# Cross attention on TensorE with block-diagonal queries of 128 rows

**Profiler page.** The page is one execution under the profiler, slowest core; times in us unless marked ns, Lnnn a source line. Parts: engine busy times, 40 slices in busy tenths (PEclk is TensorE's granted clock), DMA queues, the critical chain, the costliest instruction groups (busy, mean ns, idle before and its releaser), DMA issues.

```text
span 1138.0 us, 19322 instructions
## 1 busy us (share of the span) xinstructions
PE 908.5 (80%) x7744; PEld 798.3 (70%) x7744; DVE 589.1 (52%) x1131; ACT 332.8 (29%) x541; POOL 373.3 (33%) x219
## 2 busy tenths in 40 slices
PE   4997678886778697999956989876777887958994
PEld 4886467765666686999945868675565666758994
DVE  3765333434433153578667765654433444337886
ACT  2533123222222361543311121222223232312331
POOL 2624303235313231424034596942001020023441
PEclk9987666677665787999978999997677767568998
DMA  5202522233220211121010000015023222001210
GB/s 192 56 21 60 135 64 69 61 81 101 89 61 21 79 47 37 38 75 38 1 33 1 1 1 0 19 34 133 18 57 89 64 68 55 9 28 42 55 41 29
DMA packets 34804, 59.87 MB, mean 53 GB/s; under 512 B 5297, under 2 KB 27729, under 8 KB 33605
## 3 DMA queue, kind: packets, MB, share of 16 engines
q1 hardware_dynamic: 34186, 56.12, 17.2%
q10 hardware_dynamic: 542, 2.68, 0.7%
HBM read 35.16 MB, written 0.82 MB: 32 GB/s over the span
## 4 chain that ended last, share of the span: by engine, by line
PE 59%; DVE 17%; issue 7%; ACT 5%; DMA 5%; POOL 3%; SPq 3%; DVEq 0%; POOLq 0%; ACTq 0%
PE PB L1429 33%; PE PB L1632 5%; PE PB L1596 5%; PE PB L1647 4%; DMA k<-ksL 3%; PE PB L1874 3%; SPq L277 2%; PE PB L1625 2%; PE PB L1855 2%; ACT xp L760 2%; DVE xmx L1139 1%; DVE xn L954 1%; DVE kg L1309 1%; DVE ksL L1039 1%; PE PB L1655 1%
## 5 line engine op out<-in xcount | busy, mean ns | idle before, releaser
L1596 PE MATMUL PB<-k,q 32*100 32x362 f32 x256 | 97.2, 533 | 89.3 <-DMA k<-ksL 51.4
L1596 PEld LDWEIGHTS PB<-k,q 32*100 32x100 f32 x256 | 41.6, 216 | 121.8 <-DMA k<-ksL 54.1
L1136 DVE CUSTOM_DVE_ANT_0 masked<-PB,pen 100x361 f32<-100x361 f32 x128 | 64.7, 532 | 111.9 <-PE PB L1596 111.9
L760 ACT ACTIVATE xp<-PB 128x1600 f32<-128x1600 f32 (+1 forms) x48 | 71.8, 1497 | 161.3 <-PE PB L1632 161.3
L1139 DVE TENSOR_REDUCE xmx<-PB 100x1 fp32r<-100x361 f32 x128 | 63.8, 529 | 73.6 <-PE PB L1596 72.7
L1632 PE MATMUL PB<-q,k 32*128 32x100 f32 (+1 forms) x1536 | 91.6, 352 | 1.6 <-DMA q<-xmr 1.3
L1632 PEld LDWEIGHTS PB<-q,k 32*128 32x128 f32 (+1 forms) x1536 | 88.6, 274 | 3.6 <-issue 2.3
L1241 DVE TENSOR_TENSOR hL<-h,hH 128x400 fp32r<-128x400 f32 x64 | 63.3, 1003 | 22.9 <-ACT hH L840 22.9
L429 POOL TENSOR_TENSOR cL<-craw,cH 128x768 fp32r<-128x768 f32 x16 | 28.9, 1807 | 136.9 <-ACT cH L651 136.9
L556 POOL TENSOR_TENSOR vp<-a1v,rows 100x4096 f32<-100x4096 f32 x8 | 68.5, 8557 | 2.1 <-ACT a1v L869 2.1
L1647 PE MATMUL PB<-xp,xv 128*32 128x100 f32 (+1 forms) x1536 | 67.3, 345 | 0.1
(11 more groups left out here) (287 smaller groups left out, 2518.0 us busy)
## 6 DMA issues: line engine op xcount, KB each, us to landing
k<-ksH SPq DMA_DIRECT2D x64, 181.0 KB, 3.1
f0raw<-we_dram SPq DMA_DIRECT2D x8, 1024.0 KB, 4.9
craw<-ctxT_dram SPq DMA_DIRECT2D x16, 384.0 KB, 4.0
k<-ksL SPq DMA_DIRECT2D x32, 181.0 KB, 3.2
f1raw<-wf_dram SPq DMA_DIRECT2D x12, 384.0 KB, 3.2
mrows<-mask_dram SPq DMA_DIRECT2D x32, 142.2 KB
q<-qstH SPq DMA_DIRECT2D x32, 100.0 KB, 2.6
wraw<-wx_dram SPq DMA_DIRECT2D x5, 512.0 KB, 3.7
```

What stands on the lines that cost most here:

```text
L760: nc.scalar.activation(xa["p"][0:CHUNK[c], c].rearrange("p j g q -> p j (g q)"), PB[0:CHUNK[c], 2:6, 0:2 * ST], ACT.Exp).then_inc(sem("x_e ...
L1136: ins = nc.vector.tensor_tensor_reduce(xa["masked"][:, h % 2], sc, xa["pen"][:, s % 3, 0:S2], 1.0, -3e38, ALU.add, ALU.max, at)
L1596: nc.tensor.matmul(PB[0:S, h % 2, 0:NK], xa["q1"][s // 2 % 2][rr, h // 4, s % 2], xa["k2"][s % 3][rr, h // 4], start=True, stop=True).then ...
```

**Timings so far.**

- median of 3 runs: 1148.82 us (1148.42 to 1158.46)
- profiled execution: 1139.76 us, span 1138.0 us
- TensorE busy (matmul): 908.5 us, 80%
- TensorE busy (weight load): 798.3 us, 70%
- VectorE busy: 589.1 us, 52%
- ScalarE busy: 332.8 us, 29%
- GpSimd busy: 373.3 us, 33%
- granted TensorE clock, mean: 0.796

**Task.**

```python
q = _split_heads(query @ Wq.T + bq, B)
k = _split_heads(key @ Wk.T + bk, B)
v = _split_heads(value @ Wv.T + bv, B)
scores = jnp.einsum('bhqd,bhkd->bhqk', q, k) / math.sqrt(HEAD_DIM)
scores = jnp.where(mask[:, None, :, :] == 0, NEG_INF, scores)
attn = jax.nn.softmax(scores, axis=-1)
out = jnp.einsum('bhqk,bhkd->bhqd', attn, v)
```

**Patch.**

- The queries of one sequence are written block-diagonally: q1b (ScalarE, four copies of 32 partitions into a cleared tile) and q2b (GpSimd, a product with a 0/1 column per block). Stationary or moving, the operands of all key and query products then have 128 rows, and a score product yields four heads at once in 400 columns.
- A score unit is one key chunk of eight heads in two banks (six units per sequence in place of three of four banks); each has its own exponential, and the value products follow in two batches of 24 in place of three of 16.
- The mask's penalty is added by one product of 100 rows for each bank in place of 16 products of 32 rows for each chunk; the tiles that held the mask by rows are gone.
- The negative maxima are handed on in two halves, each by four transfers.
- SyncE's order, the banks and the placing of several tiles change with it; weights of a1 come in three pieces in place of two.

TensorE, products:

```diff
 def maxima(s, *heads):
     for h in heads if s < s0 + B else ():
         if h == 0:
             pe.wait_ge(sem("x_k2"), 64 * (s + 1))
-            pe.wait_ge(sem("x_q1"), 64 * (s // 2 + 1))
+            pe.wait_ge(sem("x_q1b"), 4 * s + 4)
         free(h % 2, "x_mx", 16 * s + h + 1)
-        rr = slice(32 * (h % 4), 32 * (h % 4) + 32)
-        nc.tensor.matmul(PB[0:S, h % 2, 0:NK], xa["q1"][s // 2 % 2][rr, h // 4, s % 2], xa["k2"][s % 3][rr, h // 4], ...)
+        nc.tensor.matmul(PB[0:S, h % 2, 0:NK], xa["q1b"][s % 3][:, h % 4, h // 4], xa["k2"][s % 3][:, h // 4], ...)
...
-def scores(s, c, groups):
-            if l == "x0":
-                for turn in range(4):
-                    for i in range(4):
-                        rr = slice(32 * i, 32 * i + 32)
-                        nc.tensor.matmul(PB[0:size, 2 + i, 0:2 * ST], xa["pens"][s % 2][rr, turn, kc],
-                                         xa["turns"][rr, turn].unsqueeze(1).broadcast_to([32, G4, S]), ...)
-        for gr in groups:
-            for half, (k_, q_) in enumerate((("k2", "q1"), ("k3", "q2"))):
-                for j in range(4):
-                    rr = slice(32 * j, 32 * j + 32)
-                    ins = nc.tensor.matmul(PB[0:size, 2 + j, S * gr:S * gr + S], xa[k_][s % 3][rr, gr, kc], xa[q_][slot][rr, gr, s % 2], ...)
+def scores(s, n, k):
+    gp, c = n // 3, n % 3
+    size, gr, bank = CHUNK[c], 2 * gp + k, 2 + 2 * (n % 2) + k
...
+    if n % 3 == 0 and k == 0:
+        pe.wait_ge(sem(f"x_m{gp}"), 64 * (s + 1))
+    free(bank, "x_exp", 6 * s + n + 1)
+    if l == "x0":
+        nc.tensor.matmul(PB[0:size, bank, 0:2 * ST], xa["pen"][:, s % 3, kc], identR[0:S, 0:S].unsqueeze(1).broadcast_to([S, 4, S]), ...)
+    nc.tensor.matmul(PB[0:size, bank, 0:2 * ST], xa["k2"][s % 3][:, gr, kc], xa["q1b"][s % 3][:, :, gr], start=l == "x1", stop=False)
+    ins = nc.tensor.matmul(PB[0:size, bank, 0:2 * ST], xa["k3"][s % 3][:, gr, kc], xa["q2b"][s % 2][:, :, gr], start=False, stop=True)
```

TensorE, order of a step (after):

```diff
+unit(0, 0, 1)
+if t:
+    attend(s - 1, 1)
+maxima(s + 1, 2)
+max_rows(s, 1)
+unit(1, 3)
...
+unit(2, 5, 6)
...
+unit(3, 8, 9)
+if t + 1 < B:
+    max_rows(s + 1, 0)
+unit(4, 10, 11)
+if t + 2 < B:
+    keys(s + 2, 0, 7)
+maxima(s + 1, 12)
+attend(s, 0)
+unit(5, 13, 14)
+maxima(s + 1, 15)
 if t + 2 < B:
-    keys(s + 2, 1, 1)
-attend(s, 1)
+    keys(s + 2, 1, 7)
```

The block-diagonal copies, new:

```diff
+# ScalarE
+def block_queries(s):
+    act.wait_ge(sem("x_q1"), 64 * (s // 2 + 1))
+    if s >= s0 + 3:
+        act.wait_ge(sem("x_sp"), 6 * (s - 2))
+    else:
+        act.wait_ge(sem("x_q1set"), 3 * int(l[1]) + s - s0 + 1)
+    for j in range(4):
+        rr = slice(32 * j, 32 * j + 32)
+        nc.scalar.activation(xa["q1b"][s % 3][rr, j], xa["q1"][rr, :, s % 2].bitcast(F32), ACT.Copy).then_inc(sem("x_q1b"), 1)
+# GpSimd
+def block_queries(s):
+    g.wait_ge(sem("x_q2"), 32 * (s // 2 + 1))
+    if s >= s0 + 2:
+        g.wait_ge(sem("x_sp"), 6 * (s - 1))
+    nc.gpsimd.tensor_tensor(xa["q2b"][s % 2][:], xa["q2"][:, :, s % 2].bitcast(F32).unsqueeze(1).broadcast_to([P, 4, G4, S]),
+                            quarter[:].unsqueeze(2).unsqueeze(3).broadcast_to([P, 4, G4, S]), ALU.mult).then_inc(sem("x_q2b"), 1)
```

More of the change, by code:

```diff
@@ L277, in keys, with queries, max_rows @@
                                 sp.dma_start(xa[to][s % 3][i::2, e::2].bitcast(F32), xa["ks"][n][64 * e:64 * e + 64].bitcast(F32)).then_inc(sem("x_" + to), 16)
-                    def queries(j):
+                    def queries(j, *which):
                         n = PAIRS * int(x[1]) + j
                         sp.wait_ge(sem("x_qL"), n + 1)
[L282 to L285, removed]
                         for to, i, half in (("q1", 0, 0), ("q1", 1, 0), ("q2", 0, 1)):
+                            if to not in which:
+                                continue
+                            if j:
+                                sp.wait_ge(sem("x_" + to + "b"), (4 if to == "q1" else 1) * (s0 + 2 * j))
+                            elif to == "q2":
+                                sp.wait_ge(sem("x_q2set"), int(x[1]) + 1)
                             for e in range(2):
-                                sp.dma_start(xa[to][j % 2][i::2, e::2].rearrange("p m b q -> p m (b q)").bitcast(F32),
+                                sp.dma_start(xa[to][i::2, e::2].rearrange("p m b q -> p m (b q)").bitcast(F32),
                                              xa["qst"][half][64 * e:64 * e + 64].bitcast(F32)).then_inc(sem("x_" + to), 16)
-                    def max_rows(s):
-                        sp.wait_ge(sem("x_mr"), s + 1)
-                        sp.dma_start(xa["q2"][s // 2 % 2][1::32, :, s % 2].bitcast(F32), xa["mr"][:].bitcast(F32)).then_inc(sem("x_m"), 16)
+                    def max_rows(s, gp):
+                        sp.wait_ge(sem("x_mr"), 2 * s + gp + 1)
+                        sp.wait_ge(sem("x_q2b"), s + 1)
+                        for j in range(4):
+                            sp.dma_start(xa["q2b"][s % 2][1:2, j, 2 * gp:2 * gp + 2].bitcast(F32), xa["mr"][j:j + 1].bitcast(F32)).then_inc(sem(f"x_m{gp}"), 16)
                     contexts(s0)
@@ L298, in _ @@
                     if x == "x0":
[L299 to L306, removed]
+                        masks(0)
+                    contexts(s0 + 1)
+                    if x == "x0":
                         keys(s0)
-                        mask_rows(1)
-                    else:
-                        contexts(s0 + 1)
+                        masks(1)
                 if l in ("x0", "x1"):
@@ L313, in _ @@
                         keys(s0)
-                    queries(0)
+                    queries(0, "q1", "q2")
                     contexts(s0 + 2)
                     keys(s0 + 1)
-                    queries(1)
-                    max_rows(s0)
+                    if l == "x0":
+                        masks(2)
+                    max_rows(s0, 0)
                     if l == "x0" and LAYERS > 3:
                         load_weights("a1", [0])
+                    queries(1, "q1")
                     for s in range(s0, s0 + B):
                         t = s - s0
-                        if l == "x0" and 1 < t + 1 < B:
-                            mask_rows(s + 1)
+                        if t in (2, 4):
+                            queries(t // 2 + 1, "q1")
+                        if t in (0, 2, 4):
+                            queries(t // 2 + 1, "q2")
+                        max_rows(s, 1)
                         if t + 3 < B:
                             contexts(s + 3)
-                        if t in (2, 4):
-                            queries(t // 2 + 1)
+                        if t + 1 < B:
+                            max_rows(s + 1, 0)
+                        if t + 2 < B:
+                            keys(s + 2)
                         if l == "x0" and t + 3 < B:
                             masks(s + 3)
[L331 to L336, removed]
+                        if l == "x0" and LAYERS > 3 and t in (3, 5):
+                            load_weights("a1", [t // 2])
                     if l == "x0" and LAYERS > 2:
@@ L517, in _ @@
                             split_context(s + 3)
-                        if l == "x0" and LAYERS > 3 and t in (3, 6):
-                            split_weights("a1", [t // 4])
+                        if l == "x0" and LAYERS > 3 and t in (2, 4, 6):
+                            split_weights("a1", [t // 2 - 1])
                         if l == "x1" and t >= 3 and t % 2:
@@ new lines, in max_rows, with exponentials @@
+                    def max_rows(s, gp):
+                        act.wait_ge(sem("x_msp"), 2 * s + gp + 1)
+                        if s or gp:
+                            act.wait_ge(sem("x_m0" if gp else "x_m1"), 64 * (s + gp))
+                        nc.scalar.activation(xa["mr"][:].rearrange("p g q -> p (g q)"), PB[0:4, 7, 0:ST], ACT.Copy, scale=-1.0).then_inc(sem("x_mr"), 1)
+                    def exponentials(s, n):
+                        gp, c, bank = n // 3, n % 3, 2 + 2 * (n % 2)
+                        act.wait_ge(sem("x_sp"), 6 * s + n + 1)
@@ L802, in _ @@
                             context_values(s + 2, 2, 7)
+                        exponentials(s, 3)
+                        if t + 1 < B:
+                            max_rows(s + 1, 0)
+                        exponentials(s, 4)
                         if t + 2 < B:
-                            upper_keys(s + 2, 1, 1)
+                            upper_keys(s + 2, 0, 7)
+                        exponentials(s, 5)
+                        if t + 2 < B:
+                            upper_keys(s + 2, 1, 7)
                         if l == "x0" and even is not None:
-                            keep_x(l, even, 0)
+                            keep_x(l, even, 3)
                         if l == "x1" and even is not None:
@@ L809, in _ @@
                             if even:
-                                keep_x(l, even - 1, 7)
```

(116 more changed lines are left out.)

163 lines of the change are left out of this document (61 added, 102 removed).

**Effect.** The edit saved 6.0% of the run time.

The kernel after takes 1082.18 us in the median (1081.28 to 1084.19, 4 runs), the kernel before 1148.76 (1148.42 to 1158.46). The ratio is 0.9404, 95% interval 0.9352 to 0.9455: 6% faster. The traces' spans are 1138.0 and 1081.1 us, 56.9 us apart; the profiled execution of before (1139.8 us) was 9 us shorter than the median of its runs, so the traces account for 57 of the 66.6 us.

A forecast was written before the change was run, and what follows sets the result against it. TensorE, at a low clock, was taken to set the pace in both cross attentions. Savings of 41 + 11 + 26 less 18 and 6 gave 54 us, so 1095 us, 8 in 10 between 1050 and 1138.

The forecast's parts named there:

- The replaced products: Both cross attentions: wide products replace each four, 11.6 to 6.5 us per sequence in the first, 5.7 to 4.3 in the second.
- the 0.18 of a stretch at full clock: Price per product of 128 rows and 400 columns, from 50 us / 276 at full clock.
- 30 of the 41: First cross attention: the penalty products' share of the saving, 5.9 less 2.2 us for each of 8 sequences.
- one batch of 1.95 us: First cross attention: each chunk's 16 penalty products take 1.95 us, so 48 take 5.9 us per sequence.
- The clock was to bring 26 us: Mean clock from about 0.67 to 0.8 shrinks 10 us of other TensorE work per step by 1.6 us, over 16 steps.
- The clock follows the rows in use, not the busy share: Cross attentions: 32-row scores get 0.53 and 0.54 though busy, 128-row products in the first feed-forward get 1.00.
- 22.44 of 25 us busy: A stretch read as 32-row scores almost alone, granted 0.53; taken as evidence that rows set the clock.
- The longer wait for the keys' transfer: Value products covering about 1.5 us of the lower keys' transfer (51.4 us in 12 waits) go ahead: 18 us added.
- The two starts: Clearing and copying block-diagonal queries lengthens the starts of the two cross attentions by some 6 us.

**Why the prediction was right in its sum and wrong in its terms.**

The time came out at 1082 us, inside the forecast range of 1050 to 1138 and 13 us under the 1095 forecast; the kernel before had 1148.8. The main cause of the gain is TensorE's granted clock: it rose from 0.64 and 0.69 to 0.83 and 0.84 in the two cross attentions, and TensorE work that the change didn't alter got 56 us cheaper there (534 three-part products, which form keys, values, queries and outputs, from 128.4 to 86.9 us of busy time, and the value products from 67.3 to 52.5). In the traces all of TensorE is busy 58 us less and the span is 57 us shorter; the other 9 us of the 66.6 between the medians are the distance of the profiled execution of before from its median. That the clock is a cause shows in the kernel after with still more work: with 168 products that nobody reads put into its waits for the keys' transfer it had a clock of 0.89 and 0.90, its other products cost 13.8 us less, and it took 1076.4 us instead of 1082.2. Ten such products in each of these waits of the kernel before changed nothing measurable (1147.3 against 1146.4 us).

The terms are judged here by the time from each product's start to the next start in the two cross attentions, idle time left out.

- **The replaced products were to save 52 us (41 in the first cross attention, 11 in the second). This step failed.** They cost 10 us more, 178.4 instead of 168.0. Scores stayed level (88.1 and 90.5 us): a wide product took 0.24 us in the mean, not the 0.18 of a stretch at full clock, as a third of the time was still at 1.2 GHz. Penalties fell by 9 us only (30.7 to 21.9), where 30 of the 41 had been counted on; the forecast had taken the price before from one batch of 1.95 us, where the next product starts 1.5 us after the batch does and all 24 batches were busy 37 us. And maxima, counted as unchanged, rose from 49.2 to 66.0 us: on 32 rows two of them often started together on different row tiles (0.003 us apart), on 128 rows one starts 0.30 us behind the other at 1.2 GHz. The kernel before with the wide penalties alone took 1144.4 us against 1147.2 without them, ratio 1.0003.
- **The clock was to bring 26 us, by a rise from 0.67 to 0.8 over 10 us of other work in each step. Right in kind, too small by more than half.** The other work was 212.0 us, not 160, and fell by 68.6. Of these some 4 us are the first product behind each return from 32-row tiles, and not the clock.
- **"The clock follows the rows in use, not the busy share" was half of it.** The busy share alone indeed doesn't decide: 22.44 of 25 us busy had gone with 0.53. But that stretch wasn't 32-row scores almost alone, as the prediction read it: 160 value products on 105 or 128 rows were busy 7.8 us of it. And rows alone don't decide either. With the maxima back on 32 rows the clock fell from 0.83 and 0.84 to 0.76 and 0.72 (1178.3 us); with 100 to 128 rows in use everywhere but only 100 columns for each load of weights in the scores it fell to 0.71 and 0.70 (1236.0 us). So the clock of the kernel after needed both the wide maxima (their rows, or that they don't change the tile; that isn't told apart) and the long streams. The Trainium skill, page "TensorE: Matmul & The Clock Gate", Part 1, says that the slow level is the default and that activity releases it; the traces agree on the two levels, though a stretch with TensorE busy 90% of the time still had 0.53.
- **A term was missing: going between 32-row tiles and 128-row products.** It costs 0.25 us there and back at 2.4 GHz and 0.38 at 1.2, and the wide product behind takes 0.08 to 0.16 us more. The kernel before did it 66 times, 34 of them not ending in value products, an estimated 11 to 18 us from these prices; the kernel after never does. This is in the start-to-start sums above and so no further gain. It is a part of why undoing one part of the change, the maxima, cost 96 us, more than all of it had brought; the lower clock is the other part, and how the 96 us divide isn't shown.
- **The longer wait for the keys' transfer was to cost 18 us.** The wait grew as forecast, 51.4 to 70.4 us, but the loss was offset: waits for VectorE's maxima shrank from 34.9 to 12.0 us, and TensorE's idle time stayed at 114 us. With the first batch of value products put behind the keys the wait fell back to 50.5 us and the kernel gained 7.6 us, not 20.
- **The two starts were to cost 6 us.** They got shorter: to the first output from 66.5 to 60.5 us in the first cross attention, with its clock from 0.63 to 0.76, and from 62.0 to 57.3 us in the second.

So the sum was near by luck. Against 54 us forecast the two cross attentions got 57 us shorter: 62 us too much was expected of the replaced products, 43 us too little of the clock's effect on the other work, and 23 us of loss in waits and starts didn't come. Not settled is how the clock's rise divides between wide scores and 128-row maxima: each was undone alone in the kernel after, neither was done alone in the kernel before, and the two losses (96 and 154 us) don't add up to the gain.

**What to carry to other kernels.**

Where the granted clock of a stage is well under 1, price a change of TensorE's products by what it does to the clock for all the work of the stage, and look there for the gain: unchanged products with the same count are the gauge. Small products on row tiles (32 rows each, on their own part of the array) are cheap next to each other (0.06 us each here) and dear between full ones (0.25 to 0.38 us for there and back, and 0.08 to 0.16 us on the product behind), so convert a whole stage or leave it. A block-diagonal operand that wastes three quarters of its multiplications can still pay, if it turns four weight loads and short streams into one long one; cutting it to 128 rows by 100 columns gave the worst of both.

**What the runs showed of the hardware that was not expected.**

- Adding 168 products of 128 rows and 400 columns to waits brought the median from 1082.2 to 1076.4 us, with the clock of the two cross attentions from 0.83 and 0.84 to 0.89 and 0.90 and their other products 13.8 us cheaper. In the kernel with 32-row products 120 such products brought no measurable gain (ratio 0.9961).
- A stage with TensorE busy 83% of the time on 100 to 128 rows (252 of 303 us), and weight loads nearly as long (237 us), was granted 0.71.
- Products of 128 rows and 100 columns, each with its own weights, started 0.18 to 0.21 us apart at 1.2 GHz, against 0.33 for 400 columns.
- One 32-row product between 128-row products cost 0.38 us more at 1.2 GHz and 0.25 us more at 2.4 GHz than one of 128 rows, and the wide product behind it 0.16 or 0.08 us more.
